# Block sums of the seven-product weights moved from VectorE to GpSimd, with a reordered short chunk and a 128-column warm-up array

### Which function is being tuned?

```
def lora_add(base, inp, A, B):
    Ab = A[layer_idx][lora_indices]
    Bb = B[layer_idx][lora_indices]
    t = jnp.einsum('bri,bni->bnr', Ab, inp)
    return base + jnp.einsum('bor,bnr->bno', Bb, t) * SCALE        # SCALE 0.5, rank 16
gate = lora_add(jnp.einsum('bnh,fh->bnf', x, W_gate), x, A_gate, B_gate)
up = lora_add(jnp.einsum('bnh,fh->bnf', x, W_up), x, A_up, B_up)
act = jax.nn.silu(gate) * up
x = x + lora_add(jnp.einsum('bnf,hf->bnh', act, W_down), act, A_down, B_down)
...
base = jnp.einsum('bsi,oi->bso', x, W)
low = jnp.einsum('bsi,bir->bsr', x, lora_A[labeler_index])          # rank 32
x = x + base + jnp.einsum('bsr,or->bso', low, lora_B_w) * 0.5
```

### What does the change do?

The four sums of each chunk's weight blocks are made by GpSimd, in a loop over all eight chunks, behind the waits for the chunk's weights and for the splitting of the sums before; VectorE's program no longer has them. Around the short chunk some splits on ScalarE and VectorE stand in another order. The array of ones has 128 columns instead of 512, and the warm-up products read it four times over by a broadcast.

```diff
--- before.py
+++ after.py
@@ -88,7 +88,7 @@
         t_stacks = [t_both[0:STACK, g, :] for g in range(2)]
         t_stack = t_stacks[0]
         own_sb = sb("own_sb", [GROUP, PAIR], F32)
-        warm = sb("warm", [P, HALF], mybir.dt.bfloat16)
+        warm = sb("warm", [P, P], mybir.dt.bfloat16)
         silu_warm = sb("silu_warm", [1, 1], F32)
         idx_raw = sb("idx_raw", [1, 2, SEQS], I32)
         idx_wrap = sb("idx_wrap", [1, 2, SEQS], I32)
@@ -470,14 +470,6 @@
                 sp.dma_start(out_t[o * P:(o + 1) * P, tok], x_full[o][:, tok]).then_inc(stored, 16)
             sp.wait_ge(stored, 16 * len(out_pieces))
 
-        @engines.gpsimd
-        def _(pool):
-            nc.gpsimd.memset(warm[:, :], 1.0).then_inc(warm_set, 1)
-
-            pool.wait_ge(b_one_hi_ready, 1)
-            last = b_one_stack[2 * GROUP:STACK, :]
-            nc.gpsimd.tensor_tensor(last, b_one_raw[2 * GROUP:STACK, :], last.bitcast(F32), ALU.subtract).then_inc(b_one_ready, 1)
-
         def t_one_of(q, tokens):
 
             return tokens_of(t_one_banks[GROUP * q:GROUP * (q + 1)].rearrange("p n c -> p (n c)"), tokens)
@@ -528,6 +520,36 @@
 
         def sum_of(s, n=1):
             return sums[:, (s - S1) * QUAD:(s - S1 + n) * QUAD]
+
+        @engines.gpsimd
+        def _(pool):
+            nc.gpsimd.memset(warm[:, :], 1.0).then_inc(warm_set, 1)
+
+            def sums_of(n, s):
+
+                def add(out, a, b, op):
+                    nc.gpsimd.tensor_tensor(by_chunk(sum_of(out)), a, b, op).then_inc(sum_ready, 1)
+
+                pool.wait_ge(w_loaded[s], 16 * ((FIRST_W + n) // 2))
+                if n == 0:
+                    pool.wait_ge(t_again_ready, 2)
+                    pool.wait_ge(t_lo_ready, 2)
+                if n > 0:
+                    pool.wait_ge(mid_lo_ready, n)
+                    pool.wait_ge(late_lo_ready, 2 * n)
+                add(S3, a_loaded(s, 0, 0), a_loaded(s, 1, 0), ALU.subtract)
+                add(S1, a_loaded(s, 1, 0), a_loaded(s, 1, 1), ALU.add)
+                pool.wait_ge(sum_ready, 4 * n + 1)
+                add(S2, a_loaded(s, 1, 1), by_chunk(sum_of(S3)), ALU.subtract)
+                pool.wait_ge(sum_ready, 4 * n + 3)
+                add(S4, a_loaded(s, 0, 1), by_chunk(sum_of(S2)), ALU.subtract)
+
+            for n in range(FC - FIRST_W):
+                sums_of(n, (FIRST_W + n) % 2)
+
+            pool.wait_ge(b_one_hi_ready, 1)
+            last = b_one_stack[2 * GROUP:STACK, :]
+            nc.gpsimd.tensor_tensor(last, b_one_raw[2 * GROUP:STACK, :], last.bitcast(F32), ALU.subtract).then_inc(b_one_ready, 1)
 
         @engines.scalar
         def _(act):
@@ -612,24 +634,27 @@
                         act.wait_ge(a_gu_loaded, 16 * SEQS)
                     nc.scalar.copy(hi, raw).then_inc(short_hi_ready, 1)
 
-            for g in range(2):
+            def copy_short_lo(g):
                 act.wait_ge(short_lo_ready, 3 * g + 1)
                 once = short_lo[:, :, g, 0:1, 0:SHORT].bitcast(F32).broadcast_to((P, HC, PAIRS_OF_SEQS - 1, SHORT))
                 nc.scalar.copy(short_lo[:, :, g, 1:PAIRS_OF_SEQS, 0:SHORT], once).then_inc(short_lo_copied, 1)
+
+            copy_short_lo(0)
             act.wait_ge(first_products_done, 1)
             act.wait_ge(w_loaded[0], 16)
             nc.scalar.copy(plain(w_hi, 0), w_raw[:, 0, :]).then_inc(w_hi_ready, 1)
             hi_of_b(0)
+            hi_of_mix(0, T1)
             hi_of_b(1)
-            hi_of_mix(0, T1)
+            copy_short_lo(1)
             hi_of_t(0, t_stacks[0], t_full)
             hi_of_mix(1, T3)
             activate(0, first_act, first_banks(0)[0])
             activate(1, silu_short, first_banks(1)[0][0:SHORT])
             hi_of_mix(2, T2)
             hi_of_t(1, t_stacks[1], t_full)
+            hi_of_front(16, 1)
             hi_of_mix(3, T4)
-            hi_of_front(16, 1)
             act.wait_ge(gate_up_done, 1)
             hi_of_b(2)
             act.wait_ge(gate_up_done, 2)
@@ -819,21 +844,6 @@
                 dve.wait_ge(front_hi_ready, n)
                 lo(by_chunk(w_block(w_lo, s, A11, 2)), front_loaded(s), by_chunk(w_block(w_hi, s, A11, 2)), front_lo_ready)
 
-            def sums_of(n, s):
-
-                def add(out, a, b, op):
-                    nc.vector.tensor_tensor(by_chunk(sum_of(out)), a, b, op).then_inc(sum_ready, 1)
-
-                if n > 0:
-                    dve.wait_ge(mid_lo_ready, n)
-                    dve.wait_ge(late_lo_ready, 2 * n)
-                add(S3, a_loaded(s, 0, 0), a_loaded(s, 1, 0), ALU.subtract)
-                add(S1, a_loaded(s, 1, 0), a_loaded(s, 1, 1), ALU.add)
-                dve.wait_ge(sum_ready, 4 * n + 1)
-                add(S2, a_loaded(s, 1, 1), by_chunk(sum_of(S3)), ALU.subtract)
-                dve.wait_ge(sum_ready, 4 * n + 3)
-                add(S4, a_loaded(s, 0, 1), by_chunk(sum_of(S2)), ALU.subtract)
-
             def lo_of_mid(n, s):
                 dve.wait_ge(mid_hi_ready, n + 1)
                 lo(w_block(w_lo, s, S1, 2), sum_of(S1, 2), w_block(w_hi, s, S1, 2), mid_lo_ready)
@@ -916,17 +926,14 @@
             dve.wait_ge(w_hi_ready, 2)
             lo(plain(w_lo, 0), w_raw[:, 0, :], plain(w_hi, 0), w_lo_ready)
             lo_of_b(0)
+            lo_of_mix(0, T1)
             dve.wait_ge(own_loaded, 16)
             dve.wait_ge(short_lo_ready, 6)
             t_of_short(0, lambda: lo_of_b(1))
             mix(T2, mix_full(T2), mix_full(T1), after=1)
             mix(T4, mix_full(T4), mix_full(T2), after=3)
-            t_of_short(1, lambda: lo_of_mix(0, T1))
-            lo_of_mix(1, T2)
+            t_of_short(1, lambda: lo_of_mix(2, T2))
             lo_of_front(1, 1)
-            dve.wait_ge(t_again_ready, 2)
-            dve.wait_ge(t_lo_ready, 2)
-            sums_of(0, 1)
             multiply(0, halves(first_act), first_banks(0)[1], first_act)
             up = first_banks(1)[1][0:SHORT]
             multiply(1, up, up, silu_short)
@@ -951,7 +958,6 @@
                 if f == FIRST_W:
                     lo_of_mix(3, T4)
                 lo_of_b(f + 1)
-                sums_of(n, 1 - s)
                 dve.wait_ge(p5_adapted_kept, n)
                 dve.wait_ge(u3_done, n)
                 add_kept(kept[1], up_bank(s), c22_ready)
@@ -1283,8 +1289,9 @@
                 half_adapters(up_bank(s), s, 1, 0, closed=True).then_inc(gate_up_done, 1)
 
             pe.wait_ge(warm_set, 1)
+            warm_columns = warm[:, :].rearrange("p (n c) -> p n c", n=1).broadcast_to((P, HALF // P, P))
             for i in range(WARM_UP):
-                nc.tensor.matmul(psum[:, 7, :], warm[:, 0:P], warm[:, :], start=True, stop=True)
+                nc.tensor.matmul(psum[:, 7, :], warm[:, :], warm_columns, start=True, stop=True)
 
             pe.wait_ge(w0_hi_ready, 1)
             for n, tok in enumerate(x_pieces[0]):
```

### Where does the old version spend its time?

One profiled execution on the slowest core, in us unless ns is written; L12 is line 12 of the kernel. 1 busy time (PEld: TensorE's weight loads), 2 busy tenths in 40 slices (PEclk: granted clock), 3 DMA queues, 4 the chain that ended last, 5 costly groups with the idle time before them and its releaser, 6 DMA issues.

```text
span 225.6 us, 3277 instructions
## 1 busy us (share of the span) xinstructions
PE 221.6 (98%) x1087; PEld 185.1 (82%) x1087; DVE 175.6 (78%) x264; ACT 116.5 (52%) x178; POOL 2.6 (1%) x6
## 2 busy tenths in 40 slices
PE   7999999999999999999999999999999999999995
PEld 3889988878888888888878888888888888889884
DVE  3786999999897989898897694316277999886873
ACT  4699796665564656656565564205232645362300
POOL 1000000000000000000000000000000300000000
PEclk9999999999999999999999999999999999999999
DMA  6983250125323323230304403496520000000045
GB/s 238 373 258 116 59 157 21 43 67 156 132 61 112 80 84 73 99 109 36 94 3 100 122 11 103 125 352 249 163 62 0 0 0 3 0 1 0 0 168 207
DMA packets 15729, 22.78 MB, mean 101 GB/s; under 512 B 2530, under 2 KB 10114, under 8 KB 15714
## 3 DMA queue, kind: packets, MB, share of 16 engines
q1 hardware_dynamic: 15712, 22.59, 31.7%
q10 hardware_dynamic: 2, 0.00, 0.0%
HBM read 20.48 MB, written 2.10 MB: 100 GB/s over the span
## 4 chain that ended last, share of the span: by engine, by line
PE 98%; POOL 0%; DVE 0%; issue 0%; POOLq 0%
PE psum L1213 34%; PE psum L1162 29%; PE psum L1436 9%; PE psum L1202 5%; PE psum L1391 4%; PE psum L1314 4%; PE psum L1226 4%; PE psum L1412 3%; PE psum L1172 2%; PE psum L1287 2%; PE psum L1298 2%; PE psum L1181 1%; PE psum L1447 1%; POOL warm L475 0%; DVE full L1153 0%
## 5 line engine op out<-in xcount | busy, mean ns | idle before, releaser
L1213 PE MATMUL psum<-parts,w_hi 128*128 128x512 f32 x224 | 70.0, 394 | 0.0
L1213 PEld LDWEIGHTS psum<-parts,w_hi 128*128 128x128 f32 x224 | 40.0, 189 | 7.3 <-issue 0.5
L1213 PE MATMUL psum<-parts,w_lo 128*128 128x512 f32 x112 | 43.6, 389 | 0.0
L779 DVE TENSOR_TENSOR w_lo<-w_raw,w_hi 128x512 fp32r<-128x512 f32 (+4 forms) x42 | 21.0, 521 | 19.1 <-ACT w_hi L682 17.4
L1162 PE MATMUL psum<-parts,w_hi 128*128 128x512 f32 x128 | 34.3, 389 | 0.0
L1162 PEld LDWEIGHTS psum<-parts,w_hi 128*128 128x128 f32 x128 | 23.9, 188 | 4.9
L1213 PEld LDWEIGHTS psum<-parts,w_lo 128*128 128x128 f32 x112 | 21.0, 188 | 4.6
L779 DVE TENSOR_TENSOR parts<-full,parts 128x1024 fp32r<-128x1024 f32 (+1 forms) x21 | 20.9, 1016 | 3.9 <-ACT parts L558 2.8
L848 DVE TENSOR_TENSOR full<-psum,full 128x512 f32<-128x512 f32 x24 | 16.5, 686 | 5.8 <-ACT full L575 3.3
L1162 PE MATMUL psum<-parts,w_lo 128*128 128x512 f32 x64 | 19.7, 389 | 0.0
L1162 PE MATMUL psum<-early_act,w_hi 128*128 128x512 f32 x64 | 17.2, 391 | 0.0
(11 more groups left out here) (128 smaller groups left out, 355.6 us busy)
## 6 DMA issues: line engine op xcount, KB each, us to landing
w_raw<-w_gate_up SPq DMA_DIRECT2D x10, 512.0 KB, 3.7
b_raw<-b_gate_up SPq DMA_DIRECT2D x72, 48.0 KB, 2.0
full<-x_t SPq DMA_DIRECT2D x6, 512.0 KB, 6.6
w_raw<-w_down SPq DMA_DIRECT2D x11, 256.0 KB, 2.8
out_t<-full SPq DMA_DIRECT2D x7, 256.0 KB, 2.4
b_raw<-b_gate_up SPq DMA_DIRECT2D x8, 96.0 KB, 2.8
full<-first SPq DMA_DIRECT2D x1, 640.0 KB, 4.5
sums<-a_gate_up SPq DMA_DIRECT2D x8, 64.0 KB, 5.0
```

The source lines that it names most:

```text
L779: nc.vector.tensor_tensor(out, raw, hi.bitcast(F32), ALU.subtract).then_inc(ready, 1)
L1213: mm = nc.tensor.matmul(out, w, v[k], start=first and k == 0 and w is w_h and v is v_hi, stop=closes and k == 1 and w is w_l, skip_group_c ...
```

### How fast was the old version?

| | |
|---|---|
| time, median of 3 runs | 227.19 us (226.94 to 227.65) |
| time of the profiled execution | 227.38 us |
| its span | 225.6 us |
| TensorE (PE) busy | 221.6 us (98%) |
| VectorE (DVE) busy | 175.6 us (78%) |
| ScalarE (ACT) busy | 116.5 us (52%) |
| GpSimd (POOL) busy | 2.6 us (1%), 6 instructions |
| DVE busy from 60 to 120 us | 53.9 us of 60 |
| chain of waits that ended last | PE 98% |

### Did it help?

Slower: a run takes 0.58% more time than it did.

| | before | changed |
|---|---|---|
| time, median of 13 runs each | 227.58 us (226.74 to 228.70) | 229.03 us (227.91 to 229.74) |
| ratio of the times | | 1.0058 (95%: 1.0039 to 1.0077) |
| profiled execution, its time and span | 227.38, 225.6 us | 229.43, 227.6 us |

The account below looks back on a forecast made before the run. TensorE was taken to bound the kernel, at 98% of the chain that ended last. Taking 1.1 us of its waits from 227.2 us gave 226.1 us, in a range of 225.2 to 227.7 us.

Parts of the forecast that it names:

- GpSimd's 3.8 us for a chunk's four sums are hidden: On GpSimd, a set of sums takes 3.8 us, hidden in a step of over 10 us, starting once earlier sums are split.
- the 0.94 us estimated: GpSimd's time for one sum of 256 columns, estimated by columns from 1.88 us for 512.
- the strongest way to slower: GpSimd and VectorE hold each other up reading SBUF; 3.8 us replaces 1.6 us saved, VectorE overruns, ending at 230.3 us.
- The 0.4 us per step: In the slower case, what each of eight steps would lose as VectorE, busy 53.9 of 60 us, overran.
- the ring is shorter by 1.6 us, so most of the 1.1 us of waits goes: In the seven-product loop, 1.6 us less VectorE work per step removes 1.1 us of TensorE's 1.6 us of waits.
- Nothing was to be counted for the start: Warm-up starts perhaps 0.3 us earlier, but TensorE's first real product still waits for first transfer and rounding, so no gain.

### Why was the prediction wrong?

The forecast was 226.1 us, faster; the change made the kernel slower by 0.58% (229.03 against 227.58 us).

**Main cause.** GpSimd's sums read SBUF while VectorE makes its splits (the subtractions that give the remainders), whose two inputs also lie in SBUF, and the two engines hold each other up. VectorE's split of a chunk's first weight blocks, 128x512 and here called the front split, went from 684 to 1116 ns in the mean over its eight occurrences. With the sums alone put back on VectorE the ratio to the kernel before was 0.9999. With the sums alone put on GpSimd it was 1.0039. With the sums left on VectorE and four idle subtractions per chunk added on GpSimd, whose results nobody uses, the kernel took 233.39 instead of 227.72 us; with eight memsets there instead, which only write, it took 227.88 against 227.56 us and the splits kept 685 ns. The Trainium skill, "SBUF — State Buffer", section "Who interferes with whom", states this rule: a VectorE instruction with two SBUF inputs contends with a GpSimd instruction that reads SBUF, not with one that only writes it. Both kernels with added GpSimd work agree with it, and so do VectorE's additions with one input in PSUM: six of them ran wholly beside the idle subtractions and took 0.67 to 0.68 us.

**The step "GpSimd's 3.8 us for a chunk's four sums are hidden" failed.** GpSimd itself was in time: the sums took 1.07 us each instead of the 0.94 us estimated, and were ready before ScalarE asked for them. What wasn't hidden was their effect on VectorE. I had the hold-up as the strongest way to slower, but as a matter of busy sums: 3.8 us in place of 1.6 us in every step, 230.3 us. The 0.4 us per step in that figure doesn't follow from its own terms: VectorE was idle 6.1 of 60 us, some 1.1 us per step, so 2.2 us more work would have overrun each step by about 1.1 us. In fact VectorE's busy time between 60 and 120 us fell from 53.9 to 48.7 us, and the hold-up counted only where a held-up split lay on the way to TensorE. The largest place is the loop's first step, where two splits of 1.22 and 0.69 us became 1.74 and 1.21 us and TensorE's wait grew from 0.35 to 1.41 us. A wait of 0.45 us for the adapters' remainder later in the same step went away, as forecast, and gave back some 0.3 us of TensorE's time. Up to 57 us, the start of the next step's run of 18 products, 0.79 us was lost. When the set of sums beside these two splits alone was put off, the wait fell back to 0.35 us, but one of 1.45 us arose at the adapters' remainder behind it, and the kernel took 228.83 us.

**The step "the ring is shorter by 1.6 us, so most of the 1.1 us of waits goes" failed too.** The waits for the adapters' remainder came to 0.9 instead of 1.1 us. The ring is: the adapters' remainder on VectorE, the sums, c11 (VectorE's addition that needs TensorE's product P1), splits and multiplies, ScalarE's copies, next remainder. Two timelines show one turn. Before (TensorE's adapters, the c11 addition, the front split, the next adapters):

```profile
104.16 0.30 PEld L1226 LDWEIGHTS psum<-t_both,b_stacks 96*128 96x128 f32 x2 [0.22 <-DVE b_stacks L779]
...
106.81 0.68 DVE L848 TENSOR_TENSOR full<-psum,full 128x512 f32<-128x512 f32 x1
...
110.28 0.69 DVE L779 TENSOR_TENSOR w_lo<-w_raw,w_hi 128x512 fp32r<-128x512 f32 x1
...
115.03 0.30 PEld L1226 LDWEIGHTS psum<-t_both,b_stacks 96*128 96x128 f32 x2 [0.24 <-DVE b_stacks L779]
```

After, the same four:

```profile
106.21 0.30 PEld L1232 LDWEIGHTS psum<-t_both,b_stacks 96*128 96x128 f32 x2 [0.22 <-DVE b_stacks L804]
...
108.21 0.69 DVE L858 TENSOR_TENSOR full<-psum,full 128x512 f32<-128x512 f32 x1 [0.40 <-PE psum L1219]
...
111.75 1.23 DVE L804 TENSOR_TENSOR w_lo<-w_raw,w_hi 128x512 fp32r<-128x512 f32 x1
...
117.05 0.30 PEld L1232 LDWEIGHTS psum<-t_both,b_stacks 96*128 96x128 f32 x2 [0.23 <-DVE b_stacks L804]
```

From the adapters to c11 the way shrank from 2.65 to 2.00 us only, since VectorE then waits for TensorE, which starts P1 behind those adapters. VectorE's waits for TensorE at its additions of this kind grew from 2.4 to 8.6 us over the kernel: most of the freed time is there. Behind c11 the way grew from 8.22 to 8.84 us, of which the front split is 0.54 us. The turn takes 10.84 instead of 10.87 us, and TensorE still waits 0.2 us in it. The 0.65 us would have been enough: without the hold-up the turn would come, by my estimate from these rows, to 2.00 + 8.22 = 10.22 us, below the 10.59 us of a step in which TensorE doesn't wait. So it is the hold-up that used up the gain. In the kernel with the sums left on VectorE and the idle subtractions added, nothing is taken from the ring and the hold-up comes on top: the same turn takes 11.43 us. Over the last six steps of the loop the changed kernel lost 0.38 us. One step, in which a wait went away, fell from 10.70 to 10.58 us, one stayed at 10.59 us, and two rose from 10.59 to about 10.84 us; the last two stayed near 10.8 us. The forecast had most of 1.1 us coming off.

**What held.** TensorE still bounds the kernel, busy 97% and with 93% of the chain that ended last (before 98%). Nothing was to be counted for the start: the short array of ones alone gave 1.0011 (0.9994 to 1.0029).

**What stays open.** The loss of 1.17 us in the traces of the loop is close to the 1.3 us by the ratio, whose interval reaches from 0.9 to 1.8 us. With the sums alone moved, the trace of the loop lost 1.62 us while the ratio says 0.9 us, so one trace isn't exact to some tenths. Whether the reordered splits help beside GpSimd's sums can't be told from ratios of 1.0058 and 1.0039 whose intervals overlap. A kernel in which the sums run on GpSimd and meet no split of VectorE's was not tried, so the 10.22 us stays an estimate.

### What carries over to other kernels?

Before moving work from VectorE to GpSimd, list which VectorE instructions will run beside it and how many of their inputs lie in SBUF: a split with both inputs in SBUF took some 0.5 us more beside 128x256 subtractions on GpSimd, and where such a one stands on the way to the bottleneck engine, that can outweigh the work taken away. And follow the freed time to the next thing VectorE waits for: of 1.6 us taken here from the chain of steps by which each turn of the loop releases the next, 0.65 us counted, because the next instruction needed a product that came no earlier. Added dummy work on GpSimd whose result nobody uses, once reading and once only writing, separates a hold-up between engines from late data in two runs.

### What did the runs show of the hardware that was not expected?

With work added on GpSimd whose results nobody uses, VectorE's eight splits of 128x512 took 1112 ns in the mean beside subtractions that read SBUF (3.9 to 5.3 us of GpSimd's time per chunk) and 685 ns beside memsets that only write it (2.90 us per chunk). All eight splits lay wholly within the memsets' time, so GpSimd's being busy isn't enough; its reads are what the slow splits have beside them. GpSimd is held up as well. In the changed kernel two sums took 1.44 us beside an addition of VectorE's with an input in PSUM (at 45.73 us), and the next two 2.85 us beside two splits with both inputs in SBUF (at 47.12 us). In later steps the first two took 1.89 or 2.42 us:

```profile
66.90 1.89 POOL L531 TENSOR_TENSOR sums<-w_raw 128x256 f32<-128x256 f32 x2 [5.55 <-DVE w_lo L804]
...
77.49 2.42 POOL L531 TENSOR_TENSOR sums<-w_raw 128x256 f32<-128x256 f32 x2 [6.86 <-DVE w_lo L804]
```

With the short array of ones alone, TensorE's twelve first real products took 2.8 us (4.89 to 7.71 us), before 3.5 us (4.74 to 8.28 us). The difference is in the first four of them, while the granted clock shows 1.00 in both. In all four profiles with the short array the first four took 0.99 to 1.01 us; in the four with the long one they took 1.10, 1.17, 1.72 and 1.85 us. No run settles why, and the time of the kernel doesn't show the gain.
